# Between the layers, row half 0 is normalised ahead of half 1's statistics, and TensorE takes router and keys by halves

## The chip, the cores and the metric

One core of a Trainium2 chip runs the whole program. The metric is the device time of one execution in microseconds (us), the median of several. The engines are TensorE (PE; its weight loads are PEld), VectorE (DVE), ScalarE (ACT), GpSimd (POOL) and SyncE (SP, which only issues DMAs here). They run apart from each other and meet at semaphores; each takes its own instructions in order.

## What is computed

Input x is 2 x 1024 rows of 256. Two layers follow, each of this form:

```
xn = layernorm(x)                      # mean and variance of each row, eps 1e-5
x  = x + attention_l(xn) + feed_forward_l(xn)
```

Layer 0: a memory (linear) attention of 16 heads and a GELU feed-forward in fp8. Layer 1, of which the change touches the start:

```
kvc    = xn @ wkv_a                    # 128 columns: 64 latent, 64 rope keys
latent = rms_norm(kvc[..., :64]) * kv_norm_w
logits = xn @ W_router                 # 8 experts; sigmoid, bias, the best 2, weights
gate   = xn @ W_gate + shared lora + expert loras weighted by the router
up     = xn @ W_up   + ...             # as gate
hidden = silu(gate) * up;  out = hidden @ W_down + ...
q      = xn @ wq; causal attention of 16 heads over the latent; @ wo
```

## The kernel before

The rows go through in four chunks n = 0 to 3 of 512 rows (two batches of two). A chunk is four tiles t of 128 rows, and a half g is two tiles (0, 1 or 2, 3). The order is written out by hand for each engine: `layer0(0)`, then for each n `layer1(n)` and `layer0(n + 1)`. Chunk n's attention result is added during `layer0(n + 1)`, in four tiles: `output(t)` on VectorE (`add_output`, L877), after TensorE's `output_half`. Layer 0 of a chunk ends with the feed-forward product in two halves; ScalarE copies each out of PSUM as `fb` (L645).

Between the layers VectorE does, for g = 0 and 1: `add_feed_forward(g)` (L1012, which finishes x of the half and waits for `fb`), two `bn_stats` (L1018), two `bn_aggr` (L1021) and variance plus eps (L1024, which releases GpSimd's power of -1/2, L406). After half 0 it does `output(2)`. Only then come `normalise_rows` (L822, two tiles for each half, waiting for `rstd` of that half), `output(3)`, and in `layer1` for each half the bf16 split of the turned rows, `XH` (L1050) and `XL` (L1051). In chunk 0 there are no outputs, and two weight products' low parts (L848) stand between `normalise_rows` and the split; after the split four small splits (L1040 to L1043) stand ahead of the router. `linked(ins)` makes VectorE wait for its own instruction.

TensorE, at the end of `layer0`, runs `stay_awake` (L1385): 8 matmuls of no use (10 in chunk 0) that keep it busy. Then `transposes` of both halves (L1364), each followed by ScalarE's copy `xnT` (L594). Then the router with the loras' first products (136 columns, fp32, L1537; two for each tile) for all four tiles, which releases `ra_ready`; the keys product (six matmuls for each tile, L1354 to L1356 through `split3`) for all four tiles, which waits for `XL` by halves and releases `kvc_ready`. Then `gate_up(0)` and the first side of `gate_up(1)`, 18 matmuls of 512 columns. Then TensorE waits for `xaw_ready` and turns `xaw` (L1588).

ScalarE answers `ra_ready` with a tanh (L653). VectorE ranks the experts from it in a chain of small instructions (L1057 to L1070) and writes `xaw` (L1075, two instructions). ScalarE's high part of the turned `xaw` (L658), VectorE's low part (L1089) and `gate_up_experts(0)` follow.

Of the kernel before, what the change touches and what calls it, by code (L numbers as in the profile page):

```python
# [12 lines left out]
TPC = CH // 128  # L13
KD = D // 128
# [23 lines left out]
def fused_two_layers(nc, x_in, const_in, wq0_in, wo0_in, mem_in, mnorm_in, mrow_in, bw_in, bwself_in,  # L38
# [6 lines left out]
    with ctx:  # L45
        def sb(name, shape, dt=fp32):
            return ctx.enter_context(nc.sbuf_tensor(name, shape, dt))

        def sem(name):
            return ctx.enter_context(nc.semaphore(name))  # L50
# [29 lines left out]
        KVH = sb("KVH", [128, KD, 128], bf16)  # L80
        KVL = sb("KVL", [128, KD, 128], bf16)
        kvw = sb("kvw", [128, KVR])
        ra = sb("ra", [128, KD, 136])
# [16 lines left out]
        XH = sb("XH", [128, KD, CH], bf16)  # L100
        XL = sb("XL", [128, KD, CH], bf16)
# [74 lines left out]
        xnT = cut.take(KD * CH).rearrange("p (k n) -> p k n", k=KD)  # L176
# [33 lines left out]
        ps = ctx.enter_context(nc.psum_tensor("ps", [128, 8, 512], fp32))  # L210

        def token_major(bank, t):

            return ps[:, bank + t // 2, (t % 2) * 256:(t % 2) * 256 + D]

        def token_major_all(bank):
            return ps[:, bank:bank + 2, :].rearrange("p b (t d) -> p (b t) d", t=2)
# [34 lines left out]
        S = {n: sem(n) for n in names}  # L252
# [70 lines left out]
        def turned_rows(i, g):  # L323

            return ps[:, (6 if i % 2 else 0) + g, :].rearrange("p (k n) -> p k n", k=KD)
# [456 lines left out]
        def _(dve):  # L782
# [11 lines left out]
            def linked(ins):  # L794

                k_link[0] += 1
                ins.then_inc(link, 1)
                dve.wait_ge(link, k_link[0])
# [15 lines left out]
                    s = slice(2 * g, 2 * g + 2)  # L814
                    v.tensor_scalar(ve[:, s], mv[:, s, 1], LN_EPS, None, ALU.add).then_inc(S["var_ready"], 1)

            def normalise_rows(n, l):
                i, c = 2 * n + l, n % NC
                for g in range(2):
                    dve.wait_ge(S["rstd_ready"], 2 * i + g + 1)  # L820
                    for t in (2 * g, 2 * g + 1):
                        ins = v.tensor_scalar(xn[:, t, :], xg[:, c, t, :], mv[:, t, 0:1], rstd[:, t:t + 1],  # L822
                                              ALU.subtract, ALU.mult)
                    ins.then_inc(S["xn_ready"], 1)
# [49 lines left out]
            def add_output(n, t):  # L874

                dve.wait_ge(S["o_ready"], n * TPC + t + 1)
                v.tensor_tensor(xg[:, n % NC, t], xg[:, n % NC, t], ps[:, output_bank(n, t), 0:D],  # L877
                                ALU.add) \
                    .then_inc(S["out_added"], 1)
# [14 lines left out]
            def layer0(n, prev, last_context=None):  # L894

                def output(t):
                    if prev is not None:
                        add_output(prev, t)
# [8 lines left out]
                if prev is None:  # L907
                    normalise_rows(n, 0)
                    v.tensor_copy(identb[:, :], ident)
                    v.tensor_copy(maskb[:, :], const[:, C_MASK:C_MASK + 128])  # L910
                    dve.wait_ge(prep_act, 2)
                    own(v.tensor_reduce(bsm[:, 2:3], bsm[:, 4:8], AX.X, ALU.add))
                    own(v.reciprocal(bsm[:, 3:4], bsm[:, 2:3]))
                    own(v.tensor_tensor(bsm[:, 9:10], bsm[:, 8:9], bsm[:, 3:4], ALU.mult))
                    rows_low(n)
# [93 lines left out]
                def add_feed_forward(g):  # L1009
                    dve.wait_ge(S["fb_ready"], 2 * n + g + 1)  # L1010
                    ts = slice(2 * g, 2 * g + 2)
                    linked(v.tensor_tensor(xg[:, c, ts], token_major_all(6)[:, ts], fb[:, ts], ALU.add))  # L1012

                for g in range(2):
                    add_feed_forward(g)
                    ts = range(2 * g, 2 * g + 2)
                    for t in ts:
                        ins = v.bn_stats(stats[:, t, :], xg[:, c, t, :])  # L1018
                    linked(ins)
                    for t in ts:  # L1020
                        ins = v.bn_aggr(mv[:, t, :], stats[:, t, :])  # L1021
                    linked(ins)
                    s = slice(2 * g, 2 * g + 2)
                    v.tensor_scalar(ve[:, s], mv[:, s, 1], LN_EPS, None, ALU.add).then_inc(S["var_ready"], 1)  # L1024
                    if g == 0:
                        output(2)
                normalise_rows(n, 1)
                output(3)
                if prev is None:
                    query_weights_low(2)  # L1030
# [14 lines left out]
            def layer1(n):  # L1045
# [240 lines left out]
                return lambda: context_low(H // 2 - 1)  # L1286

            layer0(0, None)
            for n in range(B * NC):
                last_context = layer1(n)  # L1290
                if n + 1 < B * NC:
                    layer0(n + 1, n, last_context)
                else:
                    last_context()
# [5 lines left out]
        def _(pe):  # L1300
            mm = nc.tensor.matmul
# [49 lines left out]
            def split3(ps_out, pairs, start=True, stop=True):  # L1351

                for i, ((lh, ll), (rh, rl_)) in enumerate(pairs):
                    mm(ps_out, lh, rh, start=start and i == 0, stop=False)  # L1354
                    mm(ps_out, lh, rl_, start=False, stop=False)  # L1355
                    last = mm(ps_out, ll, rh, start=False, stop=stop and i == len(pairs) - 1)  # L1356
                return last

            def transposes(i):
                for g in range(2):  # L1360
                    pe.wait_ge(S["xn_ready"], 2 * i + g + 1)
                    for k in range(KD):
                        for t in (2 * g, 2 * g + 1):
                            last = nc.tensor.transpose(turned_rows(i, g)[:, k, (t % 2) * 128:(t % 2) * 128 + 128],  # L1364
                                                       xn[:, t, k * 128:k * 128 + 128], ident)
                    last.then_inc(S["xT_ready"], 1)
# [21 lines left out]
            def layer0(n, prev, last_context=None):  # L1388
# [19 lines left out]
                if prev is None:  # L1408
                    pe.wait_ge(ld["ident"], 16)
                    transposes(2 * n)  # L1410
                    pe.wait_ge(wq0_split, 2)
# [115 lines left out]

            def layer1(n):
                b, c = n // NC, n % NC
                transposes(2 * n + 1)  # L1530
                if n == 0:
                    pe.wait_ge(ld["kva"], 48)
                for t in range(TPC):
                    if t % 2 == 0:
                        pe.wait_ge(S["xnT_ready"], 2 * n + 1 + t // 2)
                    for k in range(KD):
                        last = mm(token_major(4, t)[:, 0:136], xnT[:, k, t * 128:t * 128 + 128], ra[:, k, :],  # L1537
                                  start=k == 0, stop=k == KD - 1)
                last.then_inc(S["ra_ready"], 1)
                if n == 0:  # L1540
                    pe.wait_ge(prep_small, 5)
                for t in range(TPC):
                    if t % 2 == 0:
                        pe.wait_ge(S["xsplit_ready"], 2 * n + 1 + t // 2)
                    tok = slice(t * 128, t * 128 + 128)
                    last = split3(ps[:, 6, tok], [((XH[:, k, tok], XL[:, k, tok]), (KVH[:, k, :], KVL[:, k, :]))
                                                  for k in range(KD)])
                last.then_inc(S["kvc_ready"], 1)

                def gate_up(m, sides=(0, 1)):  # L1550
                    m0, w = FM[m]
# [35 lines left out]
                for t in range(TPC):  # L1587
                    last = nc.tensor.transpose(ps[:, 7, t * 128:t * 128 + 128], xaw[:, t, :], ident)  # L1588
# [7 lines left out]
                for t in range(TPC):  # L1596
                    last = nc.tensor.transpose(ps[:, 7, t * 128:t * 128 + 128], ktok[:, t, :], ident)
# [12 lines left out]
                def both_halves(dst, high_over_low, high_twice, low_over_zero, stop):  # L1610

                    mm(dst, high_over_low, high_twice, start=False, stop=False)
                    return mm(dst, high_over_low, low_over_zero, start=False, stop=stop)
# [15 lines left out]
                for m in range(NM):  # L1629
                    pe.wait_ge(S["hs_ready"], n * NM + m + 1)  # L1630
                    for t in range(TPC):
                        tok, dst = slice(t * 128, t * 128 + 128), ps[:, 1, t * 64:t * 64 + 64]
                        if m < NM - 1:
                            split3(dst, [((HH[:, m, tok], HL[:, m, tok]), (ADH[:, m, :], ADL[:, m, :]))],
                                   start=m == 0 and t == 0, stop=False)
                        else:
                            last = both_halves(dst, HH[:, m, tok], ADH[:, m, :], ADL[:, m, :], stop=t == TPC - 1)
# [5 lines left out]
                for t in range(TPC):  # L1643
                    last = nc.tensor.transpose(ps[0:64, 0, t * 128:t * 128 + 128], zw[:, t, :], ident)
# [3 lines left out]
                for t in range(TPC):  # L1648
                    tok = slice(t * 128, t * 128 + 128)
                    last = both_halves(token_major(6, t), Z2[:, tok], BDH[:, :], BDL[:, :], stop=t % 2 == 1)  # L1650
# [283 lines left out]
```

## Time and profile before

| | |
|---|---|
| median of 3 runs | 954.75 us (954.21, 954.75, 958.86) |
| the profiled execution, its own time | 957.12 us |
| its span, first to last instruction | 955.0 us |
| TensorE busy | 906.7 us, 95% |
| VectorE busy | 770.7 us, 81% |
| ScalarE busy | 558.1 us, 58% |
| GpSimd busy | 293.4 us, 31% |
| mean granted TensorE clock | 0.996 |

The busy time of an engine is an average over stages of different kinds. Whether an edit moves the end is read from the place where it acts: which engine waits there, and for whom.

### The profile page before, as it was taken

What the parts mean: (1) busy time and instruction counts of PE and PEld (TensorE: products, weight loads), DVE (VectorE), ACT (ScalarE), POOL (GpSimd) and SP (SyncE); (2) the same over time, 40 slices, a digit from 0 to 9 for tenths busy, and PEclk for the clock granted to TensorE, in tenths of its full rate; (3) what the DMA queues carried; (4) which work ended last, traced back from release to release, by engine and by line L of the source; (5) the groups of instructions that cost most, each with busy time, mean ns of one, the idle gap of its engine ahead of it and who ended that gap; (6) DMA issues with size and microseconds to landing.
All of it is one profiled execution on the core that took longest, in us unless ns stands there. A gap on an engine that the chain in (4) does not pass through costs nothing.

```text
span 955.0 us, 24475 instructions
## 1 busy us (share of the span) xinstructions
PE 906.7 (95%) x8897; PEld 608.9 (64%) x9018; DVE 770.7 (81%) x1650; ACT 558.1 (58%) x1122; POOL 293.4 (31%) x378
## 2 busy tenths in 40 slices
PE   3998899998999999999999999999899999999998
PEld 1475566776656567666666665677565756666676
DVE  4888678888785899999977867888878589899993
ACT  1453357775423577787865135778443357787873
POOL 1521067551012722223210107655000362323221
PEclk9999999999999999999999999999999999999999
DMA  9503000000010000000000100000000000000000
GB/s 324 200 21 134 2 1 1 1 0 1 1 45 1 2 1 1 0 0 0 1 1 1 45 2 1 2 0 1 1 1 23 1 1 2 1 0 0 0 1 23
DMA packets 12581, 20.18 MB, mean 21 GB/s; under 512 B 1708, under 2 KB 10908, under 8 KB 12004
## 3 DMA queue, kind: packets, MB, share of 16 engines
q1 hardware_dynamic: 11716, 17.84, 5.4%
q10 hardware_dynamic: 800, 1.45, 0.4%
q8 instruction: 44, 0.72, 0.3%
q14 instruction: 21, 0.17, 0.1%
HBM read 17.19 MB, written 2.10 MB: 20 GB/s over the span
## 4 chain that ended last, share of the span: by engine, by line
PE 83%; DVE 8%; ACT 3%; issue 3%; POOL 1%; DMA 1%; ACTq 0%; POOLq 0%; DVEq 0%
PE ps L1355 8%; PE ps L1354 8%; PE ps L1356 8%; PE ps L1730 6%; PE ps L1731 6%; PE ps L1709 6%; PE ps L1729 5%; PE ps L1748 5%; PE ps L1766 3%; PE ps L1765 3%; PE ps L1767 3%; PE ps L1673 3%; PE ps L1441 3%; PE ps L1481 2%; PE ps L1712 2%
## 5 line engine op out<-in xcount | busy, mean ns | idle before, releaser
L728 ACT ACTIVATE arena<-ps 128x512 bf16<-128x512 f32 (+1 forms) x352 | 183.3, 521 | 87.0 <-PE ps L1748 69.9
L1183 DVE TENSOR_REDUCE pm<-ps 128x1 f32<-128x512 f32 (+3 forms) x384 | 205.5, 548 | 23.9 <-PE ps L1709 10.5
L1197 DVE TENSOR_TENSOR arena<-ps,arena 128x512 bf16<-128x512 f32 (+1 forms) x352 | 203.6, 587 | 23.5 <-ACT ps L729 21.7
L729 ACT ACTIVATE ps<-ps 128x512 f32<-128x512 f32 (+1 forms) x352 | 182.8, 519 | 0.0
L1765 PE MATMUL ps<-LAT,arena 128*128 128x65 bf16 x1152 | 141.6, 193 | 2.8 <-DVE arena L1197 2.4
L1766 PE MATMUL ps<-LAT,arena 128*128 128x64 bf16 x1152 | 142.3, 195 | 0.0
L1767 PE MATMUL ps<-LAT,arena 128*128 128x65 bf16 x1152 | 140.7, 191 | 0.0
L1730 PE MATMUL ps<-arena,KTH 128*128 (+4 forms) x384 | 125.0, 326 | 1.9
L1731 PE MATMUL ps<-arena,KTL 128*128 (+4 forms) x384 | 123.4, 326 | 0.0
L1765 PEld LDWEIGHTS ps<-LAT,arena 128*128 128x128 bf16 x1152 | 109.0, 96 | 17.7 <-DVE arena L1197 3.7
L1766 PEld LDWEIGHTS ps<-LAT,arena 128*128 128x128 bf16 x1152 | 108.0, 97 | 17.8
L1729 PE MATMUL ps<-arena,KTH 128*128 (+3 forms) x348 | 111.4, 320 | 1.1 <-DVE arena L1197 0.7
L1767 PEld LDWEIGHTS ps<-LAT,arena 128*128 128x128 bf16 x1152 | 108.8, 99 | 0.0
L1709 PE MATMUL ps<-KTH,arena 128*128 128x512 bf16 (+3 forms) x332 | 104.2, 317 | 2.4 <-DVE pm L1183 0.6
L1748 PE MATMUL ps<-maxd,onesb 128*128 128x512 bf16 (+3 forms) x318 | 101.8, 320 | 1.1 <-POOL maxd L471 1.1
L492 POOL TENSOR_TENSOR arena<-arena,linv 128x256 f32<-128x256 f32 x64 | 39.2, 613 | 170.3 <-DVE linv L1202 168.9
L513 POOL TENSOR_TENSOR arena<-arena,const 128x256 f32<-128x256 f32 x64 | 46.5, 727 | 129.1 <-ACT arena L695 128.5
L695 ACT COPY arena<-ps 128x512 f32<-128x512 f32 x64 | 37.5, 585 | 59.8 <-PE ps L1356 59.8
L471 POOL TENSOR_TENSOR maxd<-identb,nm 128x512 bf16<-128x512 bf16 x32 | 33.3, 1039 | 94.0 <-DVE nm L1190 61.0
L1712 PE MATMUL ps<-maskb,identb 128*128 128x128 bf16 x256 | 55.9, 218 | 1.3
L406 POOL TENSOR_TENSOR rstd<-ve,nhalf 128x2 f32<-128x2 f32 x16 | 11.6, 732 | 140.5 <-DVE ve L1024 136.4
L1731 PEld LDWEIGHTS ps<-arena,KTL 128*128 128x128 bf16 x384 | 37.5, 98 | 26.8
(268 smaller groups left out, 2150.2 us busy)
## 6 DMA issues: line engine op xcount, KB each, us to landing
xg<-x_dram SPq DMA_DIRECT2D x4, 512.0 KB, 4.9
arena<-wg_dram SPq DMA_DIRECT2D x1, 2048.0 KB, 14.7
arena<-wqT_dram SPq DMA_DIRECT2D x1, 2048.0 KB, 11.5
arena<-wo_dram SPq DMA_DIRECT2D x1, 2048.0 KB, 9.2
out_dram<-xg SPq DMA_DIRECT2D x4, 512.0 KB, 2.9
arena<-wgu_dram SPq DMA_DIRECT2D x1, 1376.0 KB, 14.1
const<-const_dram ACTq DMA_DIRECT2D x1, 1088.0 KB, 12.1
arena<-wl_dram SPq DMA_DIRECT2D x1, 1024.0 KB, 18.5
```

The costliest lines, as they stand in the source:

```text
L728: nc.scalar.activation(PH[:, p, cols], s, ACT.Exp)
L729: nc.scalar.activation(s, s, ACT.Exp).then_inc(S["ph_ready"], 1)
L1183: v.tensor_reduce(pm[:, par, at:at + 1], ps[:, bank, 0:w], AX.X, ALU.max, negate=True) \
L1197: v.tensor_tensor(PL[:, p, cols], ps[:, score_bank(c, u), cols], PH[:, p, cols], ALU.subtract) \
L1709: last = mm(ps[:, bank, 0:w], query(QTH, h, t, t + 1), KTH[:, half * 512:half * 512 + w], start=True, stop=half < c)
L1729: mm(dst, KTH[:, key], qh, start=k == 0, stop=False)
L1730: mm(dst, KTH[:, key], ql, start=False, stop=False)
L1731: mm(dst, KTL[:, key], qh, start=False, stop=False)
L1748: last = mm(ps[:, score_bank(c, u), at:at + (TPC - t0) * 128], onesb[:, :], maxd[:, par, t0:TPC, :].rearrange("p t c -> p (t c)"), start=F ...
L1765: mm(dst[:, 0:65], PH[:, p, tok], LAT[:, j, 0:65], start=u == 0 and t == 0, stop=False)
L1766: mm(dst[:, 0:64], PH[:, p, tok], LAT[:, j, 65:129], start=False, stop=False)
L1767: last = mm(dst[:, 0:65], PL[:, p, tok], LAT[:, j, 0:65], start=False, stop=u == NU - 1 and t == TPC - 1)
```

## The change

On VectorE, normalising half 0 moves up to just behind `add_feed_forward(1)`, ahead of half 1's statistics. `output(2)` moves from behind half 0's variance to behind the whole normalising. On TensorE the order of the work becomes: transposes 0, router 0, transposes 1, keys 0, router 1, keys 1. Before it was transposes 0 and 1, router 0 and 1, keys 0 and 1. `ra_ready` and `kvc_ready` are still released by the last half. No instruction of arithmetic is added or removed.

```diff
-            def normalise_rows(n, l):
+            def normalise_rows(n, l, halves=(0, 1)):
                 i, c = 2 * n + l, n % NC
-                for g in range(2):
+                for g in halves:
                     dve.wait_ge(S["rstd_ready"], 2 * i + g + 1)
...
                 for g in range(2):
                     add_feed_forward(g)
+                    if g:
+                        normalise_rows(n, 1, (0,))
                     ts = range(2 * g, 2 * g + 2)
...
                     v.tensor_scalar(ve[:, s], mv[:, s, 1], LN_EPS, None, ALU.add).then_inc(S["var_ready"], 1)
-                    if g == 0:
-                        output(2)
-                normalise_rows(n, 1)
+                normalise_rows(n, 1, (1,))
+                output(2)
                 output(3)
...
-            def transposes(i):
-                for g in range(2):
+            def transposes(i, halves=(0, 1)):
+                for g in halves:
...
-                transposes(2 * n + 1)
+                def router(g):
+                    pe.wait_ge(S["xnT_ready"], 2 * n + 1 + g)
+                    for t in (2 * g, 2 * g + 1):
+                        for k in range(KD):
+                            last = mm(token_major(4, t)[:, 0:136], xnT[:, k, t * 128:t * 128 + 128], ra[:, k, :],
+                                      start=k == 0, stop=k == KD - 1)
+                    if g:
+                        last.then_inc(S["ra_ready"], 1)
+
+                def keys(g):
+                    pe.wait_ge(S["xsplit_ready"], 2 * n + 1 + g)
+                    for t in (2 * g, 2 * g + 1):
+                        tok = slice(t * 128, t * 128 + 128)
+                        last = split3(ps[:, 6, tok], [((XH[:, k, tok], XL[:, k, tok]), (KVH[:, k, :], KVL[:, k, :]))
+                                                      for k in range(KD)])
+                    if g:
+                        last.then_inc(S["kvc_ready"], 1)
+
+                transposes(2 * n + 1, (0,))
                 if n == 0:
                     pe.wait_ge(ld["kva"], 48)
-                (router for t in 0 to 3, a wait for xnT at t = 0 and 2)
+                router(0)
+                transposes(2 * n + 1, (1,))
                 if n == 0:
                     pe.wait_ge(prep_small, 5)
-                (keys for t in 0 to 3, a wait for XL at t = 0 and 2)
+                keys(0)
+                router(1)
+                keys(1)
```

## Rows read from the trace of the kernel before

**Rows 1.** The page's chain of work that ended last: shares of the span by engine.
```profile
PE 83%; DVE 8%; ACT 3%; issue 3%; POOL 1%; DMA 1%; ACTq 0%; POOLq 0%; DVEq 0%
```

**Rows 2.** Timeline, TensorE, chunk 1: start us, duration us, work, [idle before <-releaser].
```profile
263.87 1.89 PE L1385 MATMUL ps<-onesb 128*128 128x512 bf16 x8
266.55 0.66 PE L1364 MATMUL ps<-const,arena 128*128 128x128 f32 x4 [0.79 <-DVE arena L822]
...
268.05 2.03 PE L1537 MATMUL ps<-ra,arena 128*128 128x136 f32 x16
269.92 0.22 PE L1354 MATMUL ps<-KVH,XH 128*128 128x128 bf16 x1
...
271.20 0.22 PE L1356 MATMUL ps<-KVH,XL 128*128 128x128 bf16 x1
...
275.14 0.60 PE L1588 MATMUL ps<-const,arena 128*128 128x128 f32 x4
...
278.26 0.40 PE L1354 MATMUL ps<-arena,BGH 64*128 64x512 bf16 x2
```

**Rows 3.** Timeline, VectorE, chunk 1.
```profile
263.49 0.17 DVE L1024 TENSOR_SCALAR ve<-mv 128x2 f32<-128x2 f32 x1
263.57 0.42 DVE L877 TENSOR_TENSOR xg<-xg,ps 128x256 f32<-128x256 f32 x1
263.90 0.68 DVE L1012 TENSOR_TENSOR xg<-ps,arena 128x512 f32<-128x512 f32 x1
...
265.69 0.17 DVE L1024 TENSOR_SCALAR ve<-mv 128x2 f32<-128x2 f32 x1
265.77 0.73 DVE L822 TENSOR_SCALAR arena<-xg,mv,rstd 128x256 f32<-128x256 f32 x2
266.76 0.73 DVE L822 TENSOR_SCALAR arena<-xg,mv,rstd 128x256 f32<-128x256 f32 x2 [0.27 <-POOL rstd L406]
...
267.87 0.43 DVE L1050 CAST XH<-arena 128x512 bf16<-128x512 f32 x1
268.33 0.69 DVE L1051 TENSOR_TENSOR XL<-arena,XH 128x512 bf16<-128x512 f32 x1
...
269.39 0.69 DVE L1051 TENSOR_TENSOR XL<-arena,XH 128x512 bf16<-128x512 f32 x1
270.35 0.18 DVE L1057 TENSOR_SCALAR arena<-arena 128x32 f32<-128x32 f32 x1 [0.26 <-ACT arena L653]
...
274.05 0.75 DVE L1075 TENSOR_TENSOR arena<-ps,arena 128x256 f32<-128x256 f32 x2
...
276.90 0.68 DVE L1089 TENSOR_TENSOR arena<-ps,arena 128x512 bf16<-128x512 f32 x1
```

**Rows 4.** Timeline, GpSimd, chunk 1.
```profile
263.74 0.71 POOL L406 TENSOR_TENSOR rstd<-ve,nhalf 128x2 f32<-128x2 f32 x1 [40.98 <-DVE ve L1024]
265.94 0.79 POOL L406 TENSOR_TENSOR rstd<-ve,nhalf 128x2 f32<-128x2 f32 x1 [1.49 <-DVE ve L1024]
```

**Rows 5.** Timeline, ScalarE, chunk 1.
```profile
262.76 0.58 ACT L645 CAST arena<-ps 128x512 bf16<-128x512 f32 x1 [1.16 <-PE ps L1519]
267.25 0.59 ACT L594 COPY arena<-ps 128x512 f32<-128x512 f32 x1 [3.90 <-PE ps L1364]
...
270.12 0.20 ACT L653 ACTIVATE arena<-ps 128x32 f32<-128x32 f32 x1 [1.28 <-PE ps L1537]
```

**Rows 6.** Timeline, VectorE and TensorE, chunk 0.
```profile
73.95 0.69 DVE L1012 TENSOR_TENSOR xg<-ps,arena 128x512 f32<-128x512 f32 x1 [1.70 <-ACT arena L645]
...
82.11 0.18 DVE L1057 TENSOR_SCALAR arena<-arena 128x32 f32<-128x32 f32 x1
...
86.61 0.65 PE L1588 MATMUL ps<-const,arena 128*128 128x128 f32 x4 [0.96 <-DVE arena L1075]
```

**Rows 7.** Stretches: start:end us, length, busy of PE, PEld, DVE, ACT, POOL, PEclk, DMA.
```profile
107.00:109.60 2.60, 0.00 (x0) 0.00 (x0) 1.92 (x4) 1.59 (x3) 0.00 (x0) 1.00 0.00 0
...
110.00:113.40 3.40, 3.40 (x19) 2.40 (x17) 2.20 (x4) 1.10 (x2) 0.00 (x0) 0.50 0.02 5
```

More of the change, by code:

```diff
@@ L1529, in layer1 @@
                 b, c = n // NC, n % NC
-                transposes(2 * n + 1)
+                def router(g):
[15 more added lines that the diff above has]
+                transposes(2 * n + 1, (0,))
                 if n == 0:
                     pe.wait_ge(ld["kva"], 48)
[L1533 to L1539, printed above, removed]
+                router(0)
+                transposes(2 * n + 1, (1,))
                 if n == 0:
                     pe.wait_ge(prep_small, 5)
[L1542 to L1548, printed above, removed]
+                keys(0)
+                router(1)
+                keys(1)
                 def gate_up(m, sides=(0, 1)):
```

## The prediction

> **What bounds the kernel now.** I read the chain of waits first: 83% of what ended last is TensorE, 8% VectorE, 3% ScalarE [rows 1]. TensorE sets the time, and an edit counts only where it moves TensorE's next work. So I went on to the timelines of the four boundaries, one for each chunk. Chunks 1, 2 and 3 repeat each other to 0.02 us, so chunk 1 stands for three.
>
> In chunk 1 TensorE starts its 8 matmuls of no use at 263.87; at 0.2155 us apiece they are issued by 265.6. It is idle 0.79 us before half 0's transposes at 266.55, which follow VectorE's normalising of half 0 (265.77 + 0.73 = 266.50) by 0.05 [rows 2, 3]. The router takes 1.87 us from start to start (268.05 to 269.92), so 0.93 a half; the 24 keys matmuls step by 0.0557 and end their slots at 271.26, so 0.67 a half [rows 2]. The next 18 matmuls of 512 columns run to 275.14, where the turning of `xaw` starts at once: `xaw` was ready at 274.80, 0.34 us ahead [rows 2, 3]. Two queues arrive there together, then: TensorE with no more than 0.34 us to give, and VectorE's router chain, which began 0.23 after ScalarE's tanh at 270.12 [rows 3, 5]. Whichever is later after the change sets everything behind it.
>
> **VectorE, chunks 1 to 3.** Moved, not added: two normalising instructions and one output tile. The instructions are the same; what I count is new idle time.
> - Half 0's variance ends at 263.66 as before. `add_feed_forward(1)` takes the place of `output(2)` at 263.57 (its `fb` was copied by 263.34, [rows 5]) and ends at 264.26. GpSimd's power for half 0 ends at 264.45 [rows 4], seen 0.03 later: normalising half 0 runs 264.48 to 265.21. It was 266.50, so half 0 comes 1.29 us earlier.
> - From the end of the add to the variance was 265.69 - 264.58 = 1.11, of which about 0.04 is the link. Half 1's variance now starts at 265.13 + 1.07 = 266.20. Variance to normalising of half 1 was 266.76 - 265.69 = 1.07 [rows 3]: it runs 267.27 to 268.00, 0.51 later than before. In that gap VectorE has nothing in its queue that it may do: both outputs and the splits stand behind the waiting instruction. Before, 0.73 us of half 0's normalising filled this gap.
> - `output(2)` and `output(3)` follow at 267.92 and 268.25 (step 0.33, from L877 to L1012), and `XH` of half 0 starts at 268.58 instead of 267.87: 0.71 later. Before, this start was set by ScalarE's copy (267.84, [rows 5]); now that copy is done a us earlier and it is VectorE that is late. `XL` of half 0 ends at 269.73, of half 1 at 270.79.
>
> **TensorE, chunks 1 to 3.** Transposes 0 start at 265.6, when the 8 matmuls are out, the copy ends near 266.9, and router 0 runs 266.95 to 267.9. Transposes 1 wait for 268.05 and run to 268.7. Keys 0 now wait for `XL` of half 0: 269.78. Queued behind that wait on TensorE is router 1, whose own input is ready at 269.4, and for router 1 waits the whole expert ranking. Keys 0 take until 270.45, router 1 until 271.38, keys 1 until 272.05. So `gate_up` starts 272.05 - 271.26 = 0.79 later, and the router ends 271.38 - 269.92 = 1.46 later.
> The ranking chain on VectorE waits for the tanh, so it moves by the full 1.46: `xaw` is ready at 276.26, TensorE reaches the place at 275.93, and turning starts at 276.31, 1.17 later than 275.14. The low part of the turned `xaw` ends at 277.58 + 1.46 = 279.04 while TensorE needs it at 278.26 + 1.17 = 279.43 [rows 2, 3]: no more is added. Price: 1.17 us each, 3.51 for three.
>
> **Chunk 0.** VectorE was idle 1.70 us before `add_feed_forward(1)` [rows 6]; this is where half 0 could have been normalised for nothing, but the add stands ahead of it in the new order and waits for the same `fb`. So 0.73 less the overlap of 0.08, 0.65, goes in ahead of half 1's variance, and GpSimd's wait is no longer filled. The two weight parts and the splits behind it have no slack: all of VectorE is 0.65 late, up to the ranking (82.11, no idle before it). TensorE already waits 0.96 there for `xaw` [rows 6]; its keys end some 1.2 us later by the same working, which the 0.96 and VectorE's own 0.65 together hold, so 0.65 remains. Price: 0.65.
>
> **GpSimd.** The power took 0.79 us while VectorE was normalising beside it, 0.71 beside the output tile [rows 4]. Half 1's now runs beside an idle VectorE, so 0.08 may come back each time, 0.32 in all; below that I see no reason for a gain. The moved `output(2)` hides: no half of the output product waits for it, and the store of the chunk leaves under 1 us later, off every engine's path. The half 0 that is ready 1.29 us early buys nothing: router 0 is done early, and TensorE then stands in front of transposes 1 and keys 0.
>
> **Sum.** 3.51 + 0.65 = 4.16 at most, 3.84 with the power's share back; I take 4.0. The profiled execution took 957.12 us (span 955.0 and 2.1 around it), so its like would take 961.1. The median shown is 2.4 lower, 954.75: I predict 958.8, which is 0.42% slower. About 0.5%, 4.8 us, is what a measurement here tells from no change.
>
> **Clock.** The one piece of idle time of 2.73 us on TensorE, of which 107.00 to 109.60 is a part, was followed by 3.4 us at a granted clock of 0.50, 1.2 GHz, which costs 1.7 us of work; the idle 0.79 at the boundary was not [rows 2, 7]. After the change there are pieces of about 0.7, 0.1, 1.1 and 0.3 us, with some 2.2 us of work in the 4.2 us from 265.6, where 3.1 stood. I take nothing for it and keep 1.7 us a boundary as the other end.
> [...]
>
> **Rivals.**
> - **The clock falls at the boundaries.** For it: a third less work in each stretch. Against: no single piece is half of 2.73. One spell of half clock costs 1.7 us, four cost 6.8: 960.5 to 965.6. It decides once the work in those 4.2 us is too thin to hold 2.4 GHz. 11%.
> - **TensorE's queue costs less than worked out.** If the wait of keys 0 were not in front of router 1, keys 1 would follow `XL` of half 1 at 270.84 and end at 271.51, 0.25 late, and the tanh would still come early enough for 0.25 to be all. Then 3 x 0.25 + 0.65 = 1.4: 956.1. Against: the order is written, and `XL` of half 0 lies behind two outputs. 16%.
> - **Faster.** Router 0 and transposes 0 (0.93 and 0.6 us) leave the path because they are done in TensorE's idle time, and nothing else binds: some 0.9 us gained at each boundary, 951.1. This holds from the point where `XL` of half 0 is ready when transposes 1 end (268.7). I have it at 269.73, and half 0 would have to be split in the idle time ahead of half 1's normalising. 8%.
> - My own case, +3 to +5.2 us, 65%; a third of it lies above the 4.8 us bound, as the runs of before scatter (954.21 to 958.86).
>
> Together: faster 0.08, same 0.16 + 0.42 = 0.58, slower 0.11 + 0.23 = 0.34. The range that leaves out no more than 2 in 10 goes from 955.5 (the second rival, less a little) to 963.0 (three spells of the clock less a little); my case alone is 957.7 to 960.0.
>
> **What would show it.** Right: in chunks 1 to 3 `XH` of half 0 starts 0.7 us later against the variance of half 0, keys 0 start right behind `XL` of half 0, router 1 ends about 1.4 us later, and turning `xaw` has an idle time before it that ends with VectorE. VectorE has a wait of 0.9 us for `rstd` before half 1's normalising. In chunk 0 the idle time before turning `xaw` shrinks from 0.96 to under 0.6. Wrong: `XH` of half 0 not late, or no wait at keys 0, or a granted clock of 0.50 anywhere near the boundaries, or the later stages giving the time back.

## The result and the profile after

The changed kernel takes 960.8 us (median of 19 runs), the kernel before 955.63 (19 runs): ratio 1.0053, interval 1.0039 to 1.0067, or 3.7 to 6.4 us slower. The prediction was 958.8 (955.5 to 963.0) and +4.0 us. In a later series of runs the changed kernel came out at 1.0048 (1.0026 to 1.0070). The median lies just on the far side of the 0.5% bound.

The profiled execution has a span of 960.6 us against 955.0, which is 5.6 more. To see where it went I use one measure for each chunk: the **boundary**, from VectorE's first `add_feed_forward` (L1012) to TensorE's turning of `xaw` (L1588 before, L1601 after).

| | chunk 0 | chunk 1 | chunk 2 | chunk 3 | sum against before |
|---|---|---|---|---|---|
| before | 16.33 | 13.44 | 13.44 | 13.45 | |
| after | 16.89 | 14.68 | 14.67 | 14.67 | +4.25 |

The start-up is 1.36 us longer (71.64 against 70.28 us at the first L1012), the boundaries 4.25 us; together 5.61. The stretches between and behind the boundaries differ by -0.17 to +0.07 us, in sum by nothing: no time is given back later and none is added.

VectorE, after, chunk 1, from the timeline:

```profile
265.25 0.17 DVE L1026 TENSOR_SCALAR ve<-mv 128x2 f32<-128x2 f32 x1
265.33 0.68 DVE L1012 TENSOR_TENSOR xg<-ps,arena 128x512 f32<-128x512 f32 x1
266.31 0.73 DVE L822 TENSOR_SCALAR arena<-xg,mv,rstd 128x256 f32<-128x256 f32 x2 [0.30 <-POOL rstd L406]
266.96 0.75 DVE L1020 BATCH_NORM_STATS2 stats<-xg 128x6 f32<-128x256 f32 x2
...
268.03 0.17 DVE L1026 TENSOR_SCALAR ve<-mv 128x2 f32<-128x2 f32 x1
269.01 0.73 DVE L822 TENSOR_SCALAR arena<-xg,mv,rstd 128x256 f32<-128x256 f32 x2 [0.81 <-POOL rstd L406]
269.66 0.74 DVE L877 TENSOR_TENSOR xg<-xg,ps 128x256 f32<-128x256 f32 x2
270.32 0.42 DVE L1051 CAST XH<-arena 128x512 bf16<-128x512 f32 x1
270.77 0.69 DVE L1052 TENSOR_TENSOR XL<-arena,XH 128x512 bf16<-128x512 f32 x1
...
273.62 0.18 DVE L1058 TENSOR_SCALAR arena<-arena 128x32 f32<-128x32 f32 x1 [1.09 <-ACT arena L653]
```

Half 0's normalising indeed comes early: 1.06 us behind the first variance's start, where it was 2.28 [rows 3]. The price is the new idle time in brackets: 0.30 and 0.81 us for `rstd`, where 0.27 stood. `XH` of half 0 starts 5.07 us behind the first variance instead of 4.38.

TensorE and ScalarE, after, the same chunk:

```profile
267.35 0.60 PE L1365 MATMUL ps<-const,arena 128*128 128x128 f32 x4
268.62 1.19 PE L1537 MATMUL ps<-ra,arena 128*128 128x136 f32 x8 [0.68 <-ACT arena L594]
269.80 0.66 PE L1365 MATMUL ps<-const,arena 128*128 128x128 f32 x4
271.52 0.23 PE L1355 MATMUL ps<-KVH,XH 128*128 128x128 bf16 x1 [1.07 <-DVE XL L1052]
...
273.19 0.22 PE L1355 MATMUL ps<-KVH,XH 128*128 128x128 bf16 x1
...
278.13 0.66 PE L1601 MATMUL ps<-const,arena 128*128 128x128 f32 x4 [0.22 <-DVE arena L1076]
```
```profile
273.39 0.20 ACT L653 ACTIVATE arena<-ps 128x32 f32<-128x32 f32 x1 [2.31 <-PE ps L1537]
```

Before, TensorE waited 0.79 us ahead of half 0's transposes [rows 2] and, in a line that those rows leave out, 0.34 ahead of half 1's:

```profile
267.55 0.66 PE L1364 MATMUL ps<-const,arena 128*128 128x128 f32 x4 [0.34 <-DVE arena L822]
```

These two waits for the normalising, 1.13 us, have become three others, 1.97 us: 0.68 for ScalarE's copy, 1.07 for `XL` of half 0 at keys 0, and 0.22 for `xaw`. The second half of the router stands between the keys (272.2 to 273.2) and so the tanh comes 8.14 us behind the first variance instead of 6.63 [rows 3, 5].

Chunk 0 and GpSimd, after:

```profile
76.03 0.74 DVE L822 TENSOR_SCALAR arena<-xg,mv,rstd 128x256 f32<-128x256 f32 x2
...
78.73 0.73 DVE L822 TENSOR_SCALAR arena<-xg,mv,rstd 128x256 f32<-128x256 f32 x2 [0.81 <-POOL rstd L406]
```
```profile
88.53 0.66 PE L1601 MATMUL ps<-const,arena 128*128 128x128 f32 x4 [0.29 <-DVE arena L1076]
```
```profile
265.50 0.71 POOL L406 TENSOR_TENSOR rstd<-ve,nhalf 128x2 f32<-128x2 f32 x1 [40.98 <-DVE ve L1026]
268.28 0.69 POOL L406 TENSOR_TENSOR rstd<-ve,nhalf 128x2 f32<-128x2 f32 x1 [2.07 <-DVE ve L1026]
```

The half that was normalised early in chunk 0 waited for `fb` like the add in front of it. The idle time before turning `xaw` shrank from 0.96 [rows 6] to 0.29. GpSimd's second power takes 0.69 instead of 0.79 [rows 4] now that VectorE is idle beside it.

The 1.36 us of start-up are TensorE's clock. Start-up stretch before, then after (columns as in rows 7):

```profile
24.00:35.40 11.40, 10.38 (x38) 4.22 (x37) 10.44 (x15) 5.29 (x6) 4.00 (x7) 0.85 1.03 366
```
```profile
24.00:35.40 11.40, 11.40 (x30) 4.26 (x28) 9.02 (x11) 3.94 (x5) 6.08 (x9) 0.62 1.07 379
```

The granted clock (third number from the end: 0.85, then 0.62) is lower in the second. The code of this stretch is the same in both. How much of it runs at 1.2 GHz differs from run to run: over the 13 traces of all kernels, which share this code, its granted clock goes from 0.96 down to 0.56, and the first L1012 comes at 67.89 to 73.08 us, the later the lower the clock, with small exceptions. The times of whole runs also go in steps with the clock: with a mean granted clock of 0.996 the kernel before took 955.2 us on average (52 runs of the three series of experiments), with 0.993 958.9 (21 runs). At 0.993 the changed kernel took 962.5 (7 runs) and 963.2 (4 runs of the later series), at 0.996 960.0 and 960.5 (2 runs each). At like clocks the change therefore costs 3.6 to 5.2 us, around the 4.25 of the boundaries. At the boundaries the clock held, 1.00 in each stretch:

```profile
263.00:267.00 4.00, 4.00 (x33) 3.02 (x31) 3.14 (x10) 0.94 (x2) 0.71 (x1) 1.00 0.00 0
267.00:272.00 5.00, 3.26 (x28) 2.41 (x27) 4.05 (x14) 1.17 (x2) 0.69 (x1) 1.00 0.13 45
272.00:279.00 7.00, 6.72 (x50) 4.17 (x49) 5.47 (x19) 0.96 (x3) 0.00 (x0) 1.00 0.39 121
```

### The profile page after: what moved, and what is told of

It is laid out like the page before. It is cut to its first block, busy times and chain, and to the rows that moved or that the text cites. A ratio compares the mean times of both kernels' runs of the same rounds, so it can differ in the third digit from the quotient of the medians.

```text
span 960.6 us, 24479 instructions
## 1 busy us (share of the span) xinstructions
PE 911.2 (95%) x8897; PEld 609.8 (63%) x9018; DVE 770.9 (80%) x1650; ACT 558.0 (58%) x1122; POOL 292.1 (30%) x378
## 4 chain that ended last, share of the span: by engine, by line
PE 81%; DVE 10%; ACT 3%; issue 3%; POOL 1%; DMA 0%; ACTq 0%; POOLq 0%; DVEq 0%
PE ps L1355 7%; PE ps L1356 7%; PE ps L1357 7%; PE ps L1743 6%; PE ps L1744 6%; PE ps L1722 6%; PE ps L1742 5%; PE ps L1761 5%; PE ps L1779 3%; PE ps L1778 3%; PE ps L1780 3%; PE ps L1686 3%; PE ps L1442 3%; PE ps L1482 2%; PE ps L1725 2%
```

## The experiments

The theory: the boundary is a chain through both engines, and the change lengthens it twice, on VectorE by idle time ahead of half 1, on TensorE by putting the second router half behind the keys' wait. The rivals are in the expectations. The intervals of the totals are 3 to 4 us wide and the boundaries repeat to 0.03 us wherever the clock held, so the boundaries decide and the totals check.

**Each half of the change alone.** First VectorE's new order with TensorE's old one; then TensorE's new order with VectorE's old one.

> VectorE's part of the change alone, TensorE's order as before (transposes, routers, keys, each for both halves). Let the boundary be the time from VectorE's first add_feed_forward of a chunk to the start of TensorE's turning of xaw: before 16.33 us in chunk 0 and 13.44 in chunks 1 to 3, changed kernel 16.89 and 14.68. My account: XL of half 0 and 1 about 0.7 late, but TensorE has both routers ahead of the keys, so it is only late by transposes 1 (0.6). Chunks 1 to 3: 14.05 each (+0.61), chunk 0: 16.9 (+0.57). Total +2.4 us. Rival (the queue on TensorE costs nothing, VectorE's delay is all): the boundary is as long as in the changed kernel, 14.68, total +4.3. Rival (only the clock's spells made the changed kernel longer): boundaries as here, but the total +1 or more above the sum of the boundaries.

> TensorE's new order alone (transposes 0, router 0, transposes 1, keys 0, router 1, keys 1), VectorE as before. My account: XL of half 0 is ready at 269.02 in the trace of before, so keys 0 hardly wait, but transposes 1 are put behind ScalarE's first copy and router 0, and router 1 behind keys 0: router 1 ends some 1.1 later and keys 1 0.7 later. Boundaries: chunks 1 to 3 14.25 (+0.8), chunk 0 16.75 (+0.4). Total +2.8. Rival (TensorE's order is harmless, all comes from VectorE): boundaries 13.44 and 16.33, total 0.

VectorE alone: boundaries 16.89 and 13.94 (+2.04 in sum), total 957.44 against 956.06, ratio 1.0011 (0.9995 to 1.0028). TensorE alone: 16.89 and 14.46 (+3.62), total 959.91, ratio 1.0037 (1.0021 to 1.0053). So neither half is harmless and TensorE's order is the worse one. VectorE's part cost 0.11 us less per chunk than expected (13.94 for 14.05), TensorE's 0.21 more (14.46 for 14.25) and 0.14 more in chunk 0; the rivals' 14.68 and 13.44 did not come. In chunk 0 either costs 0.56 and both together no more. In chunks 1 to 3 they cost 0.50 and 1.02 alone, 1.24 together. TensorE, first with VectorE's part alone, then with TensorE's part alone:

```profile
265.70 0.60 PE L1365 MATMUL ps<-const,arena 128*128 128x128 f32 x4
268.15 0.66 PE L1365 MATMUL ps<-const,arena 128*128 128x128 f32 x4 [1.85 <-DVE arena L822]
268.64 2.03 PE L1538 MATMUL ps<-ra,arena 128*128 128x136 f32 x16
```
```profile
266.60 0.66 PE L1364 MATMUL ps<-const,arena 128*128 128x128 f32 x4 [0.79 <-DVE arena L822]
267.93 1.19 PE L1536 MATMUL ps<-ra,arena 128*128 128x136 f32 x8 [0.68 <-ACT arena L594]
268.96 0.60 PE L1364 MATMUL ps<-const,arena 128*128 128x128 f32 x4
270.24 1.19 PE L1536 MATMUL ps<-ra,arena 128*128 128x136 f32 x8
```

In the first, half 0's early transposes buy nothing: TensorE waits 1.85 us for half 1. In the second, router 0 has to wait 0.68 for the copy of the half just turned. Before, half 1's transposes ran during that copy.

The total of VectorE's part alone was lower than its boundaries say, so it was run once more beside the changed kernel itself.

> e1_vector_only once more, beside the changed kernel on the same chip: its boundaries add up to +2.0 us against before, its total came out at +0.6 to +1.1. If the sum of the boundaries is the whole effect, the total is now +2 within its interval and 2.2 below the changed kernel. Rival (VectorE's order alone gives back a microsecond elsewhere): +0.6 again.

> The changed kernel itself, beside the other two on the same chip. Boundaries 16.89 and 14.68, together +4.25; total +4.2 against before. Rival (something beyond the boundaries, a clock lower on average): +5 or more.

VectorE alone: 957.12 against 955.53, ratio 1.0021 (1.0001 to 1.0041), boundaries 13.93; chunk 0's was 17.13 this time, 0.24 more than in the first run of the same kernel. There TensorE's clock fell, although 10 useless matmuls stand ahead:

```profile
75.77 0.71 PE L1365 MATMUL ps<-const,arena 128*128 128x128 f32 x4 [2.05 <-DVE arena L822]
76.28 3.67 PE L1538 MATMUL ps<-ra,arena 128*128 128x136 f32 x16
79.79 0.22 PE L1355 MATMUL ps<-KVH,XH 128*128 128x128 bf16 x1
```

From 75.77 to 79.79 the granted clock is 0.58, and the router takes 3.51 us from start to start, where 1.87 is its length at the full clock. In the first run the same idle piece (2.04 us) stands there and the clock held. The larger part of the delay fell into the 0.96 us for which TensorE waited for `xaw` in that run. Later in the same trace the idle piece of 2.73 us [rows 7] was for once not followed by a slow stretch: the way from turning `xaw` to the next boundary took 173.38 us, against 174.8 to 175.13 in the other twelve traces. So the span of this one execution holds a gain of 1.7 us that the first run's (175.12) does not.

The changed kernel: 961.44, ratio 1.0048 (1.0026 to 1.0070), boundaries 16.88 and 14.67. Both intervals hold the sums of the boundaries, +2.0 and +4.25 us. They are too wide to refute the rivals: the first also holds +0.6, the second +5, and the medians lie 1.6 and 5.9 us above the kernel before. Against the second rival stands the trace, whose stretches outside the start-up and the boundaries add only 0.2 us. Whether VectorE's part alone changes how often the clock falls in chunk 0 stays open, and so does a smaller rival: 12 of the changed kernel's 28 runs had a mean clock of 0.993 or less, against 24 of 90 of the kernel before, which is too few to tell.

**Router 1 ahead of keys 0**, in the changed kernel:

```diff
-                keys(0)
                 router(1)
+                keys(0)
                 keys(1)
```

> The changed kernel with one edit: router 1 ahead of keys 0 on TensorE. If keys 0's wait for XL of half 0, with router 1 and so the whole ranking queued behind it, is what makes most of the loss, the boundary in chunks 1 to 3 falls from 14.68 to 13.75 (+0.3 against before; the tanh comes 1 us earlier and TensorE reaches the place last again), chunk 0 stays at 16.9. Total against before +1.4. Rival (VectorE's delay of 0.7 itself is what counts, the order of keys and router is not): 14.1 or more, total +2.6 or more.

Boundaries 16.90 and 13.93, total 958.31, ratio 1.0018 (1.0002 to 1.0034). Swapping two lines takes 0.75 of the 1.24 us per chunk away: the wait of keys 0, with the router queued behind it, is the larger part of the loss. The 13.75 expected was too low by 0.18. TensorE here:

```profile
269.60 0.66 PE L1365 MATMUL ps<-const,arena 128*128 128x128 f32 x4
270.93 1.19 PE L1537 MATMUL ps<-ra,arena 128*128 128x136 f32 x8 [0.68 <-ACT arena L594]
271.96 0.22 PE L1355 MATMUL ps<-KVH,XH 128*128 128x128 bf16 x1
...
277.18 0.60 PE L1601 MATMUL ps<-const,arena 128*128 128x128 f32 x4
```

Router 1 starts 1.33 behind transposes 1, as worked out. But it takes 1.03, not 0.93, and keys 0 and keys 1 follow it back to back. I had let keys 1 start at `XL` of half 1 (270.84) although keys 0 would by my own numbers not be done before 271.0. The turning of `xaw` has no wait ahead of it: TensorE comes last there again, as before the change.

The 0.49 us that are left are VectorE's. From half 1's transposes to the turning of `xaw` it takes 7.58 us here, 7.59 in the kernel before (267.55 to 275.14) and 7.59 with VectorE's part alone (268.15 to 275.74): the copy that nothing covers now (0.68 of idle time) is made up by router 0, which is already done. What differs is when half 1's transposes may start: 5.85 us behind the first `add_feed_forward` before, 6.35 with VectorE's new order, because half 1 is normalised 0.5 later. In the changed kernel the 1.24 us are these 0.50 and 0.74 more behind the transposes (269.80 to 278.13 is 8.33), which is TensorE's order.

**The outputs in the gap**, in the changed kernel:

```diff
-                normalise_rows(n, 1, (1,))
                 output(2)
                 output(3)
+                normalise_rows(n, 1, (1,))
```

> The changed kernel with one edit: output(2) and output(3) ahead of normalising half 1, in VectorE's 0.8 us of waiting for rstd. My account: XH of half 0 then starts right behind normalising (0.05 later than before instead of 0.7), keys 0 wait 0.65 less, and the boundary of chunks 1 to 3 is 14.0 (+0.55); chunk 0 has no outputs and stays at 16.89. Total +2.2. Rival (the loss lies in half 1's normalising being 0.5 late, which this doesn't mend): 14.6 or more, total +4.

Boundaries 16.88 and 14.02 as expected, total 958.31, ratio 1.0028 (1.0010 to 1.0046). The wait for `rstd` falls from 0.81 to 0.16, the wait at keys 0 from 1.07 to 0.41:

```profile
265.54 0.74 DVE L877 TENSOR_TENSOR xg<-xg,ps 128x256 f32<-128x256 f32 x2
266.44 0.74 DVE L822 TENSOR_SCALAR arena<-xg,mv,rstd 128x256 f32<-128x256 f32 x2 [0.16 <-POOL rstd L406]
```
```profile
268.30 0.23 PE L1355 MATMUL ps<-KVH,XH 128*128 128x128 bf16 x1 [0.41 <-DVE XL L1052]
```

So leaving both outputs behind half 1's normalising was one of the change's own costs: of the 1.24 us, 0.66 go when they are put into the gap. How much of that is `output(2)` alone, the one that the change moved, was not run.

**The other way round: fill the wait that the old order had.** If the chain add, statistics, power, normalising of half 1 is what counts, the kernel before has an instruction too many in it: `output(2)`. Starting from the kernel before:

```diff
-                    if g == 0:
-                        output(2)
-                normalise_rows(n, 1)
+                normalise_rows(n, 1, (0,))
+                output(2)
+                normalise_rows(n, 1, (1,))
                 output(3)
```

> The kernel before with one edit: output(2) moved from behind half 0's variance to between the normalising of half 0 and of half 1, where VectorE waits 0.27 us for rstd of half 1; TensorE as before. If what counts is the chain add, statistics, power, normalising of half 1, transposes, router, then taking 0.33 out of its start and filling the wait with it gains 0.3 in chunks 1 to 3: boundary 13.14 instead of 13.44, chunk 0 (no outputs) stays at 16.33. Total -0.9 against before. Rival (the boundary is bound by TensorE's own work, VectorE's 0.3 is hidden): 13.44 and total 0.

Boundaries 16.34 and 13.11 (-0.98 in sum), total 954.35 against 955.47, ratio 0.9979 (0.9960 to 0.9997). Half 1's transposes start 0.33 us earlier against the first add, and the boundary is shorter by the same 0.33. Then also chunk 0, where VectorE really idles:

```diff
                 for g in range(2):
+                    if g and prev is None:
+                        normalise_rows(n, 1, (0,))
                     add_feed_forward(g)
...
-                normalise_rows(n, 1, (0,))
+                if prev is None:
+                    query_weights_low(2)
+                else:
+                    normalise_rows(n, 1, (0,))
                 output(2)
                 normalise_rows(n, 1, (1,))
                 output(3)
                 if prev is None:
-                    query_weights_low(2)
                     query_weights_low(3)
```

> As e5_output_behind, and in chunk 0 the idea of the change where VectorE really idles: normalising half 0 ahead of add_feed_forward(1), inside the 1.70 us of waiting for fb, and one of the two weight low parts in the wait for rstd. My account: chunk 0's boundary falls by 0.6, from 16.33 to 15.7, the others as e5, 13.14. Total -1.5 against before. Rival (chunk 0 is bound by TensorE or by fb, VectorE's 0.6 is hidden): 16.3 in chunk 0, total -0.9.

> e6_both_gaps once more, for its interval: boundaries 15.64 and 13.11, together 1.7 us less than before. Total -1.7 against before. Rival (the gain of the boundaries is given back in the attention): 0.

Boundaries 15.64 and 13.11 (-1.68 in sum), 15.65 and 13.11 (-1.67) the second time. Totals 953.73 against 955.47, ratio 0.9984 (0.9966 to 1.0002), and 953.83 against 955.53, ratio 0.9984 (0.9965 to 1.0002). VectorE, chunk 0:

```profile
69.84 0.17 DVE L1026 TENSOR_SCALAR ve<-mv 128x2 f32<-128x2 f32 x1
70.82 0.73 DVE L822 TENSOR_SCALAR arena<-xg,mv,rstd 128x256 f32<-128x256 f32 x2 [0.81 <-POOL rstd L406]
71.70 0.69 DVE L1012 TENSOR_TENSOR xg<-ps,arena 128x512 f32<-128x512 f32 x1 [0.15 <-ACT arena L645]
...
73.50 0.17 DVE L1026 TENSOR_SCALAR ve<-mv 128x2 f32<-128x2 f32 x1
73.58 0.68 DVE L848 SCALAR_TENSOR_TENSOR WQL<-ps,WQH 128x512 bf16<-128x512 f32 x1
74.49 0.73 DVE L822 TENSOR_SCALAR arena<-xg,mv,rstd 128x256 f32<-128x256 f32 x2 [0.22 <-POOL rstd L406]
```

Here half 0's normalising stands inside the wait for `fb`, in front of the add, and costs nothing: the add still starts when `fb` comes. This is the version that beats both kernels. The gain is certain in the boundaries; in the totals each of the two intervals just includes 1. At a like clock of 0.996 the two series lie 1.5 and 1.9 us below the kernel before, which agrees.

**The filler.** The changed order has more idle pieces on TensorE. Do they leave the clock alone by themselves or only because 8 useless matmuls stand ahead of them? Both kernels without these, in chunks 1 to 3:

```diff
-                stay_awake(2, 10 if prev is None else 8)
+                if prev is None:
+                    stay_awake(2, 10)
```

> The changed kernel without TensorE's 8 useless matmuls at the boundaries of chunks 1 to 3. My account: transposes 0 start 0.35 earlier, nothing behind them moves, boundary 14.68 as long as the clock holds; total as the changed kernel. Rival (the clock): with the idle pieces of the changed order and no filler the granted clock falls to 0.50 at or behind the boundaries, each spell of 3.4 us costing up to 1.7 us: total up to 5 above the changed kernel, mean clock below 0.990.

> The kernel before without the 8 useless matmuls at the boundaries of chunks 1 to 3. TensorE is then idle 2.7 us in one piece ahead of transposes 0. Clock theory: one long piece lets the clock fall at some of the three boundaries, boundary 13.44 plus up to 1.7, total up to +5. Rival (the filler is not needed): 13.44 and the total of before.

The changed kernel without filler: 962.54 against 955.47, ratio 1.0065 (1.0042 to 1.0088), boundaries 14.74, 16.50 and 14.68; its runs' mean clock was 0.989 to 0.992. The kernel before without it: 959.67, ratio 1.0041 (1.0021 to 1.0062), boundaries 14.52, 15.09 and 14.81, mean clock 0.988 to 0.991. Stretches of the kernel before without filler, chunk 1, and of the changed one without it, chunk 2:

```profile
260.00:264.00 4.00, 1.49 (x14) 1.08 (x12) 3.78 (x14) 0.58 (x1) 1.31 (x2) 0.98 0.00 0
264.00:268.00 4.00, 3.99 (x21) 3.63 (x22) 3.21 (x7) 1.17 (x2) 0.18 (x1) 0.59 0.39 133
```
```profile
534.00:540.00 6.00, 4.01 (x25) 2.75 (x22) 4.72 (x18) 0.80 (x2) 1.40 (x2) 0.87 0.00 0
540.00:544.00 4.00, 3.39 (x23) 3.28 (x23) 1.71 (x3) 0.58 (x1) 0.00 (x0) 0.50 0.53 142
```

The clock rival was no mere possibility, then. Without the filler TensorE falls to 1.2 GHz at all three boundaries of the old order, behind one idle piece of 2.5 us (2.7 had been expected); the three boundaries are 4.1 us longer together. In the changed order, where the longest piece is 1.32 us, it falls at two of the three in the profiled execution: in chunk 2 this costs 1.83 us, in chunk 1 (0.67 over 264 to 268) only 0.06, because the slow work there fills time in which TensorE would have waited for `XL`. With the filler, the two traces of the changed kernel show a granted clock of 1.00 at all four boundaries.

## Why the prediction was right

The direction, the place and the mechanism were right, and the range held the time. The forecast of 958.8 was 2.0 us below the median, +4.0 against +5.2 measured (3.7 to 6.4). The boundaries alone, which the sum was made of, came to 4.25. The 2.0 us are 0.9 for the kernel before, whose median is 955.63 over 19 runs where three runs had given 954.75, 0.25 for the boundaries, and 0.9 by which the medians' difference exceeds the boundaries.

- **VectorE, chunks 1 to 3.** `XH` of half 0 was forecast 0.71 late and is 0.69 late. A wait of 0.9 us for `rstd`: 0.81, and the 0.1 between them is the power that I had said might come back. Right.
- **TensorE's queue.** Right in kind: keys 0 start 0.06 behind `XL` of half 0, the tanh was forecast 1.46 late and is 1.51 late, turning `xaw` 1.17 late and is 1.24. The term that was mis-sized is the router half between other work: 0.99 us from the end of keys 0 to the start of keys 1, where I took half of an unbroken router, 0.93.
- **Chunk 0.** 0.65 forecast less the power's 0.08: 0.56 measured. Right; the 0.29 left before turning shows that TensorE's own delay just fitted in.
- **Power.** From 0.79 to 0.69 or 0.70 in all four chunks. In chunk 0 it shows in the boundary. In the others it is spent again: half 0's normalising starts 1.06 behind the variance, where 264.48 gave 0.99, and the router half is longer. So "4.16 at most" was passed by 0.09: chunk 0 came out 0.09 below its price, the others 0.05 to 0.07 above theirs. That 4.0 lay so near is in part luck.
- **Clock.** No fall at the boundaries, as taken. In the total it showed elsewhere: the profiled execution had 1.36 us more start-up, in code that both share, and the medians' difference stands 0.9 above the boundaries' sum, within the interval. The forecast had bounded the scatter by three runs of before.
- **Rivals.** The second one priced the queue at nothing and said 1.4; with router 1 first the boundaries gave 2.04, because half 1's normalising is 0.5 late and nothing behind it makes that up; its arithmetic let keys 1 begin before keys 0 had ended and took the router half at its short length. The faster one failed where it was said to: `XL` of half 0 came 1.07 us after TensorE was ready for it.
- **The chances** gave "within 0.5%" 0.58 and slower 0.34; the median of 0.53% falls into the latter, though its interval covers both.

That half the change alone would also lose, and that TensorE's part is the larger, was not in the prediction; the experiments showed it.

## What to carry to other kernels

An instruction moved forward into idle time is free only if it stands in front of the wait: behind an instruction that waits for the same thing it just lengthens what follows, and what it covered before is uncovered. Splitting one engine's work by halves gives the first half early and makes the last half wait more often, here for a copy and for a split; if the consumer needs the last half, as the ranking does here, the order by kinds of work is the better one. Here, what moved the boundary one for one was the start of half 1's transposes. Before reordering, look for the one instruction in the chain to the last half that nobody behind it waits for, and put it into the nearest idle time.

## What the runs showed of the hardware

- The program's time goes in steps with TensorE's mean granted clock, though the spells at 1.2 GHz are few: 955.2 us at 0.996 and 958.9 at 0.993. The start-up alone, up to chunk 0's first L1012, took 67.89 to 73.08 us in 13 traces. A difference of 1 us between two medians of a dozen runs is within what such spells make, and times at like clocks, or stretches of the trace, tell more.
- 8 matmuls of no use, 1.9 us in idle time, held 2.4 GHz over the boundaries of chunks 1 to 3. Without them one idle piece of 2.52 us was followed by a stretch at 0.59, and the boundary took 14.52 instead of 13.44 us; in the changed order pieces of 1.32 and 0.68 us, with half 0's transposes between them, were followed by a slow stretch in two of three chunks.
- The same code does not always meet the same clock. The idle piece of 2.73 us was followed by a slow stretch in 12 of 13 traces (0.57 to 0.64 over the 4 us behind it) and not in the 13th. In that one, 0.58 stood in chunk 0 behind an idle piece of 2.05 us in spite of 10 useless matmuls, where the other trace of the same kernel has 2.04 us and kept 1.00.
- A slow stretch costs only what no wait hides: 1.83 us in one chunk, 0.06 in another of the same trace.
- GpSimd's power on 128x2 took 0.79 us beside VectorE's normalising and 0.69 beside an idle VectorE.
